# A twelve-block perceiver on one core: another step order in the L3 attention loop and at the start of the L0 cross attention

### What does this kernel compute?

```python
    x = x + _L0_xattn_ref(ctx_768, _layernorm(x, axis=-1), mask_BxS2_bk0, ...)
...
    x = x + _L3_attn_ref(_layernorm(x, axis=-1), L3_attn_q_c, L3_attn_beta, ...)
    x = x + _L3_ffn_ref(_layernorm(x, axis=-1), L3_ffn_w_gate, L3_ffn_w_up, L3_ffn_w_down)
    return x
...
    def _L0_xattn_ref(x, latents, mask, ln_x_g, ln_x_b, ln_l_g, ln_l_b, qn_g, kn_g, Wq, Wkv, Wlkv, Wo, bo):
        import jax, jax.numpy as jnp
        import numpy as np
        DIM_IN, DIM_LAT, DIM_HEAD = (192, 256, 64)
        INNER = max(DIM_LAT, DIM_IN)
        HEADS = INNER // DIM_HEAD
        SCALE = DIM_HEAD ** (-0.5)
        RMS_EPS = 1e-08
        LN_EPS = 1e-05

        def layernorm(x, g, b):
            mu = jnp.mean(x, axis=-1, keepdims=True)
            var = jnp.mean((x - mu) ** 2, axis=-1, keepdims=True)
            return (x - mu) * jax.lax.rsqrt(var + LN_EPS) * g + b

        def rmsnorm(x, gamma):
            norm = jnp.sqrt(jnp.sum(x * x, axis=-1, keepdims=True)) * x.shape[-1] ** (-0.5)
            return x / jnp.maximum(norm, RMS_EPS) * gamma
        b, n, _ = x.shape
        m = latents.shape[1]
        xn = layernorm(x, ln_x_g, ln_x_b)
        ln = layernorm(latents, ln_l_g, ln_l_b)
        q = ln @ Wq.T
        kv = jnp.concatenate([xn @ Wkv.T, ln @ Wlkv.T], axis=1)
        k, v = (kv[..., :INNER], kv[..., INNER:])
        split_heads = lambda t: t.reshape(t.shape[0], t.shape[1], HEADS, DIM_HEAD).transpose(0, 2, 1, 3)
        q, k, v = (split_heads(q), split_heads(k), split_heads(v))
        qn = rmsnorm(q, qn_g) * SCALE
        kn = rmsnorm(k, kn_g)
        attn = jnp.einsum('bhid,bhjd->bhij', qn, kn)
        full_mask = jnp.pad(mask, ((0, 0), (0, m)), constant_values=True)
        attn = jnp.where(full_mask[:, None, None, :], attn, -jnp.finfo(attn.dtype).max)
        attn = jax.nn.softmax(attn, axis=-1)
        out = jnp.einsum('bhij,bhjd->bhid', attn, v)
        out = out.transpose(0, 2, 1, 3).reshape(b, m, INNER)
        return out @ Wo.T + bo
...
    def _L3_attn_ref(x, q_c, beta, Wq, bq, Wk, bk, Wv, bv, Wo, bo):
        import jax, jax.numpy as jnp
        import numpy as np
        S, B, D, H, C = (256, 1, 256, 16, 64)
        DH = D // H

        def _xavier(key, shape):
            fan_in, fan_out = (shape[1], shape[0])
            a = float(np.sqrt(6.0 / (fan_in + fan_out)))
            return jax.random.uniform(key, shape, jnp.float32, -a, a)
        s_len, bsz, d_model = x.shape
        h, dh = (H, DH)
        c_len = q_c.shape[0]

        def proj(W, b):
            return (x @ W.T + b).reshape(s_len, bsz, h, dh).transpose(1, 2, 0, 3)
        q = proj(Wq, bq)
        k = proj(Wk, bk)
        v = proj(Wv, bv)
        qc = q_c.reshape(c_len, h, dh).transpose(1, 0, 2)
        cw = jnp.einsum('hcd,bhsd->bhcs', qc, k)
        cw = jnp.exp(cw - jnp.max(cw, axis=-1, keepdims=True))
        norm = jnp.cumsum(cw, axis=-1)
        kv = jnp.concatenate([k, v], axis=-1)
        kv_c = jnp.cumsum(cw[..., None] * kv[:, :, None, :, :], axis=3) / norm[..., None]
        k_c, v_c = (kv_c[..., :dh], kv_c[..., dh:])
        q = q / (jnp.sqrt(jnp.float32(dh)) * jnp.exp(beta)[None, :, None, None])
        sw = jax.nn.softmax(jnp.einsum('bhsd,bhcsd->bhsc', q, k_c), axis=-1)
        o = jnp.einsum('bhsc,bhcsd->bhsd', sw, v_c)
        o = o.transpose(2, 0, 1, 3).reshape(s_len, bsz, d_model)
        return o @ Wo.T + bo
...
        # in _L3_ffn_ref, for each of w_gate, w_up, w_down
        def lpbq_dequant(w):
            O, I = w.shape
            qmax = 2.0 ** (W_BITS - 1) - 1.0
            wb = w.reshape(O, I // BLOCK, BLOCK)
            s = jnp.maximum(jnp.max(jnp.abs(wb), axis=-1, keepdims=True) / qmax, 1e-12)
            wq = jnp.clip(jnp.round(wb / s), -qmax - 1.0, qmax) * s
            return wq.reshape(O, I)
```

### What does the change do?

In L3's attention a unit is spread over five steps, and each engine has its own order within a step. The reciprocals of the key sums have three buffers and the scores two (before two and three), and the turned outputs use bank 7 in place of bank 2. The weights of the last block get their scales on VectorE (largest value, scale, inverse), and GpSimd does the rest in four passes: times the inverse, add and clip above, clip below and subtract, times the scale. One set is done before the loop, and the other two in units 0 to 7, one pass per unit.

In L0's cross attention the double normalisation becomes one, with a variance term worked out for both. Engines wait for x, the constants and the weights each where they first need them; the next block's weights are requested after this block's own inputs; the squares of the queries go to ScalarE, and norms, reciprocal roots and scaling go by pairs of tiles; the two gains are applied with the copy out of PSUM; the mask bias and a large clearing are moved.

```diff
@@ begin()
-        if nxt:
-            self.load_weights(nxt, 1 - area)
-        ready = self.named(f"weights{area}_loaded"), self.loaded[area]
-        for q in (self.pe, self.dve, self.act, self.pool):
-            q.wait_ge(ready)
+        self.next, self.other = (nxt, self.areas[1 - area]), 1 - area
+        self.ready = self.named(f"weights{area}_loaded"), self.loaded[area]
+        if name != "L0_xattn":
+            self.load_next()
+            for q in (self.pe, self.dve, self.act, self.pool):
+                q.wait_ge(self.consts_ready, self.ready)
...
+    def load_next(self):
+
+        name, other = self.next[0], self.other
+        if name:
+            self.load_weights(name, other)
+        self.next_ready = self.named(f"weights{other}_loaded"), self.loaded[other]
...
@@ normalise_dve()
-        v.e.tensor_scalar(c.rstd[:, hs], c.meanvar[:, hs, 1], LN_EPS, None, ALU.add).then_inc(*v.did("variance"))
+        v.e.tensor_scalar(c.rstd[:, hs], c.meanvar[:, hs, 1], gain, shift, ALU.mult, ALU.add).then_inc(*v.did("variance"))
...
@@ l0_xattn_sp()
     sp.e.dma_start(m.last, c.dram["ctx_last"]).then_inc(*sp.did("last_rows_loaded", 16))
+    c.load_next()
...
@@ l0_xattn_pe()
-    turn_pe(c, m.q, lambda t: at("normal", TILES + t))
+    turn_pe(c, m.q, lambda t: at("normal", t))
+    pe.wait_ge(c.ready)
...
-    turn_pe(c, m.q, lambda t: at("query_gained", 0))
+    turn_pe(c, m.q, lambda t: at("query_scaled", t // 2))
...
@@ l0_xattn_act()
-    for n in (1, 3):
-        a.wait_ge(at("projected", n))
-        a.e.activation(m.q[:, 2 * n:2 * n + 2], B[4 + n], ACT.Copy).then_inc(*a.did("act_projected"))
-    turn_act(c, c.xn_features, call=1)
+    a.wait_ge(c.ready)
+    for n in range(TILES // 2):
+        a.wait_ge(at("dve_projected", n))
+        a.e.activation(c.XN[:, 2 * n:2 * n + 2], m.q[:, 2 * n:2 * n + 2], ACT.Square).then_inc(*a.did("query_squared"))
+    a.wait_ge(at("gain_ready", 0))
+    for n in range(4):
+        half, k = divmod(n, DC)
+        a.wait_ge(at("turned", 4 + n))
+        a.e.activation(c.xn_features[:, k, half * HALF:(half + 1) * HALF], B[n], ACT.Identity, scale=m.gq
+                       ).then_inc(*a.did("features"))
...
@@ l0_xattn_dve()
+    normalise_dve(c, c.X, m.q, gain=1.0 + LN_EPS, shift=LN_EPS ** 2)
+    v.wait_ge(c.consts_ready, c.ready)
+    v.e.scalar_tensor_tensor(out=m.gq, in0=c.w("qn"), scalar=L0X_DK ** -0.5, in1=c.w("kn"), op0=ALU.mult, op1=ALU.mult
+                             ).then_inc(*v.did("gain_ready"))
+    turn_dve(c, c.XT, c.w("gl"), c.w("bl"))
+    pair = lambda n: slice(2 * n, 2 * n + 2)
+    norms = lambda n: m.norm[:, n * 2 * L0X_H:(n + 1) * 2 * L0X_H]
+    for n in range(TILES // 2 + 2):
+        if n < TILES // 2:
+            v.wait_ge(at("projected", n))
+            v.e.tensor_copy(m.q[:, pair(n)], B[4 + n]).then_inc(*v.did("dve_projected"))
+        if 1 <= n <= TILES // 2:
+            v.wait_ge(at("query_squared", n - 1))
+            v.e.tensor_reduce(norms(n - 1), m.heads(c.XN[:, pair(n - 1)]), AX, ALU.add).then_inc(*v.did("dve_step"))
+            v.wait_ge(v.last())
+            v.e.tensor_scalar(norms(n - 1), norms(n - 1), 1.0 / L0X_DK, L0X_EPS ** 2, ALU.mult, ALU.max
+                              ).then_inc(*v.did("query_squares"))
+        if n >= 2:
+            q = m.heads(m.q[:, pair(n - 2)])
+            v.wait_ge(at("query_norm", n - 2))
+            v.e.tensor_tensor(q, q, each(norms(n - 2), L0X_DK), ALU.mult).then_inc(*v.did("query_scaled"))
     mask_dve(c, m)
-    normalise_dve(c, c.X, c.XN)
-    normalise_dve(c, c.XN, m.q, call=1, ready=lambda t: at("normal", t))
-    turn_dve(c, c.XT, c.w("gl"), c.w("bl"))
-    v.e.scalar_tensor_tensor(out=m.gq, in0=c.w("qn"), scalar=L0X_DK ** -0.5, in1=c.w("kn"), op0=ALU.mult, op1=ALU.mult
-                             ).then_inc(*v.did("dve_step"))
-    for n in (0, 2):
-        v.wait_ge(at("projected", n))
-        v.e.tensor_copy(m.q[:, 2 * n:2 * n + 2], B[4 + n]).then_inc(*v.did("dve_projected"))
-    v.wait_ge(v.last(), at("act_projected", 1))
-    v.e.tensor_tensor(c.XN, m.q, m.q, ALU.mult).then_inc(*v.did("dve_step"))
-    v.wait_ge(v.last())
-    v.e.tensor_reduce(m.norm, m.heads(c.XN), AX, ALU.add).then_inc(*v.did("dve_step"))
-    v.wait_ge(v.last())
-    v.e.tensor_scalar(m.norm, m.norm, 1.0 / L0X_DK, L0X_EPS ** 2, ALU.mult, ALU.max).then_inc(*v.did("query_squares"))
-    v.wait_ge(at("query_norm", 0))
-    v.e.tensor_tensor(m.heads(m.q), m.heads(m.q), each(m.norm, L0X_DK), ALU.mult).then_inc(*v.did("dve_step"))
-    v.wait_ge(v.last())
-    v.e.tensor_tensor(m.heads(m.q), m.heads(m.q), rows_of(m.gq, TILES * L0X_H), ALU.mult).then_inc(*v.did("query_gained"))
...
@@ l0_xattn_pool()
+    g.e.memset(m.spread, 0.0).then_inc(*g.did("spread_cleared"))
+    g.wait_ge(c.consts_ready)
+    normalise_pool(c)
     mask_pool(c, m)
-    normalise_pool(c)
-    normalise_pool(c, call=1)
     mhalf = c.const("mhalf")
-    g.wait_ge(at("query_squares", 0))
-    g.e.tensor_tensor(m.norm, m.norm, mhalf[:, :TILES * L0X_H], ALU.pow).then_inc(*g.did("query_norm"))
-    g.e.memset(m.spread, 0.0).then_inc(*g.did("spread_cleared"))
-    g.wait_ge(at("last_variance", 0))
-    g.e.tensor_tensor(m.last_stats[:NB, 8:9], m.last_stats[:NB, 8:9], mhalf[:NB, :1], ALU.pow).then_inc(*g.did("last_rstd"))
     rooms = [m.klat[:, TILES]] + m.own + [x1[V1:] for _, x1 in m.xt] + [x[:, 2 * DV:] for x, _ in m.xn]
     for room in rooms + [p[:, L0X_KEYS:] for p in m.p]:
         g.wait_ge(g.last())
         g.e.memset(room, 0.0).then_inc(*g.did("rooms_cleared"))
+    for n in range(TILES // 2):
+        norm = m.norm[:, n * 2 * L0X_H:(n + 1) * 2 * L0X_H]
+        g.wait_ge(at("query_squares", n))
+        g.e.tensor_tensor(norm, norm, mhalf[:, :2 * L0X_H], ALU.pow).then_inc(*g.did("query_norm"))
...
@@ l3_attn_memory()
-    m.cwT, m.rn, m.s, m.wT = rooms(2, HU * C), rooms(2, HU * C), rooms(3, HU * C), c.tmp(HU * C)
+    m.cwT, m.rn, m.s, m.wT = rooms(2, HU * C), rooms(3, HU * C), rooms(2, HU * C), c.tmp(HU * C)
...
@@
-def l3_attn_steps(weights, turn_outputs, turn_keys, turn_weights, norms, pairs, scores, outputs):
-
-    for i in range(L3A_UNITS + 3):
-        if 1 <= i <= L3A_UNITS:
-            weights(i - 1)
-        if i >= 3 and (i - 3) % DC == DC - 1:
-            turn_outputs((i - 3) // DC)
-        if i < L3A_UNITS:
-            turn_keys(i)
-        if 2 <= i < L3A_UNITS + 2:
-            turn_weights(i - 2)
-        if i < L3A_UNITS:
-            norms(i)
-        if 2 <= i < L3A_UNITS + 2:
-            pairs(i - 2)
-        if i < L3A_UNITS:
-            scores(i)
-        if 2 <= i < L3A_UNITS + 2:
-            outputs(i - 2)
+def l3_attn_step(part, u):
+
+    if 0 <= u < L3A_UNITS:
+        part(u)
...
@@ l3_attn_pe(): the parts keep their instructions, but for these waits and banks
-        pe.wait_ge(at("key_exponentials", 8 * (t // 4) + 7), at("heads_scaled", u - 3))
+        pe.wait_ge(at("key_exponentials", 8 * (t // 4) + 7), at("heads_scaled", u - 5))
...
+        pe.wait_ge(at("act_keys", u), at("inverse_norms", u - 1))
...
+        pe.wait_ge(at("masked", 2 * u + 1), at("scores_normed", u - 1), at("outputs_turned", 2 * ((u - 3) // 2) - 1))
...
+        pe.wait_ge(at("pairs_masked", 2 * u + 1), at("act_keys", min(u + 4, L3A_UNITS - 1)))
...
+    def turn_outputs(u):
+        if u % DC == DC - 1:
+            pe.wait_ge(at("heads_scaled", u), at("scores_normed", min(u + 3, L3A_UNITS - 1)))
+            for k in range(DC):
+                done = pe.e.transpose(B[7][:, k * P:(k + 1) * P], m.o[:, k * P:(k + 1) * P], c.const("eye"))
+            done.then_inc(*pe.did("heads_turned"))
+
+    for i in range(-1, L3A_UNITS + 4):
+        l3_attn_step(norms, i)
+        l3_attn_step(scores, i - 1)
+        l3_attn_step(outputs, i - 4)
+        l3_attn_step(products, i)
+        l3_attn_step(pairs, i - 3)
+        l3_attn_step(turn_keys, i + 1)
+        l3_attn_step(turn_weights, i - 2)
+        l3_attn_step(turn_outputs, i - 4)
...
@@ l3_attn_act()
+    for i in range(-1, L3A_UNITS + 2):
+        l3_attn_step(turn_keys, i + 1)
+        l3_attn_step(scores, i - 1)
+        l3_attn_step(turn_weights, i - 2)
...
@@
-DEQUANTISE_STEPS = 8
-
-
-def dequantise_dve(c, room, step):
+DEQUANTISE_STEPS = 4
+
+
+def by_block(w):
+    return w.rearrange("p (b k) -> p b k", k=L3F_BLK)
+
+
+def over_block(x):
+    return x.rearrange("p (b o) -> p b o", o=1).to_broadcast([P, x.shape[1], L3F_BLK])
+
+
+def weight_scales_dve(c, room):
 
     v = c.dve
     w, s, inv = room
-    wide = lambda x: x.rearrange("p (b o) -> p b o", o=1).to_broadcast([P, x.shape[1], L3F_BLK])
-    blocks = w.rearrange("p (b k) -> p b k", k=L3F_BLK)
-    v.wait_ge(v.last(), c.next_ready)
+    v.wait_ge(c.next_ready)
+    absmax(v, s, by_block(w)).then_inc(*v.did("dve_step"))
+    v.wait_ge(v.last())
+    v.e.tensor_scalar(s, s, 1.0 / 7.0, 1e-12, ALU.mult, ALU.max).then_inc(*v.did("dve_step"))
+    v.wait_ge(v.last())
```

(146 more changed lines are left out.)

38 lines of the change are left out of this document (7 added, 31 removed).

### Where does the old version spend its time?

The page is one execution under the profiler, slowest core; times in us unless marked ns, Lnnn a source line. Parts: engine busy times, 40 slices in busy tenths (PEclk is TensorE's granted clock), DMA queues, the critical chain, the costliest instruction groups (busy, mean ns, idle before and its releaser), DMA issues.

```text
span 3305.9 us, 45884 instructions
## 1 busy us (share of the span) xinstructions
PE 2598.3 (79%) x18381; PEld 1897.0 (57%) x18381; DVE 1819.9 (55%) x4251; ACT 1014.9 (31%) x2355; POOL 532.0 (16%) x522
## 2 busy tenths in 40 slices
PE   3899898899998887765569959999545888866593
PEld 2466646444587786452458848888324777634442
DVE  3555434466312777348411156766567777565547
ACT  1333311133210332123311135555103666332234
POOL 2222200000121001102010043333002333200000
PEclk8899999899999877887579979999857999976676
DMA  2001000222211330000276421111011111100000
GB/s 107 23 24 26 13 25 1 88 70 70 80 48 34 108 102 8 0 2 1 108 269 256 168 92 51 51 52 37 5 53 66 59 59 59 44 1 2 3 1 13
DMA packets 46964, 188.21 MB, mean 57 GB/s; under 512 B 6400, under 2 KB 20512, under 8 KB 42144
## 3 DMA queue, kind: packets, MB, share of 16 engines
q1 hardware_dynamic: 45216, 181.09, 16.0%
q0 software_dynamic: 1536, 4.20, 0.4%
HBM read 175.01 MB, written 9.18 MB: 56 GB/s over the span
## 4 chain that ended last, share of the span: by engine, by line
PE 65%; DVE 21%; ACT 7%; issue 4%; POOL 2%; DMA 1%; SPq 0%; DVEq 0%; POOLq 0%; ACTq 0%
PE bank L504 52%; DVE L_attn_scratch L3688 2%; PE bank L576 2%; PE bank L2793 2%; PE bank L514 1%; DVE stats L544 1%; ACT weights L2822 1%; PE bank L893 1%; PE bank L1933 1%; ACT L_attn_scratch L3609 1%; PE bank L3563 1%; DVE L_xattn_scratch L1883 1%; DVE L_xattn_scratch L1881 1%; PE bank L1197 1%; DVE L_xattn_parts L3180 1%
## 5 line engine op out<-in xcount | busy, mean ns | idle before, releaser
L504 PE MATMUL bank<-L_xattn_parts 128*128 128x258 f32 (+1 forms) x2304 | 414.0, 334 | 29.7 <-DVE L_xattn_parts L3180 13.7
L504 PEld LDWEIGHTS bank<-L_xattn_parts 128*128 128x128 f32 x2304 | 342.9, 192 | 84.8 <-issue 44.3
L2920 POOL TENSOR_SCALAR weights<-weights,L_xattn_scratch 128x257 f32<-128x257 f32 x256 | 234.4, 934 | 481.0 <-DVE L_xattn_scratch L2863 481.0
L504 PE MATMUL bank<-L_ffn_scratch,weights 128*128 128x512 f32 (+2 forms) x548 | 234.4, 587 | 0.0
L504 PE MATMUL bank<-L_ffn_scratch 128*128 128x128 f32 (+4 forms) x1396 | 211.2, 305 | 11.3 <-DVE L_ffn_scratch L3415 10.7
L504 PEld LDWEIGHTS bank<-L_ffn_scratch 128*128 128x128 f32 (+3 forms) x1396 | 176.6, 183 | 39.2 <-issue 17.3
L504 PE MATMUL bank<-weights,L_xattn_scratch 128*128 128x512 f32 (+2 forms) x420 | 171.5, 554 | 13.9 <-DVE L_xattn_scratch L1085 10.8
L504 PE MATMUL bank<-L_xattn_scratch 128*128 128x64 f32 (+3 forms) x928 | 162.5, 332 | 23.2 <-ACT L_xattn_scratch L942 17.0
L504 PEld LDWEIGHTS bank<-L_ffn_scratch,weights 128*128 128x128 f32 (+1 forms) x548 | 104.2, 200 | 129.7 <-issue 129.4
L2822 ACT ACTIVATE weights<-bank,L_xattn_scratch 128x257 f32<-128x257 f32 x256 | 118.3, 473 | 194.7 <-DVE L_xattn_scratch L2858 194.7
L504 PE MATMUL bank<-L_ffn_more_parts,L_ffn_parts 128*128 128x512 f32 x768 | 175.9, 392 | 0.0
(11 more groups left out here) (500 smaller groups left out, 4956.2 us busy)
## 6 DMA issues: line engine op xcount, KB each, us to landing
L_ffn_scratch<-in_s_Wgu SPq DMA_DIRECT2D x23, 2144.0 KB, 9.0
L_xattn_scratch<-in_ctx SPq DMA_DIRECT2D x54, 579.0 KB, 3.7
weights<-in_s_eW SPq DMA_DIRECT2D x32, 512.0 KB, 3.7
L_xattn_scratch<-in_ctx_twice SPq DMA_DIRECT2D x22, 579.0 KB, 3.7
XN<-in_s_eW SPq DMA_DIRECT2D x32, 256.0 KB, 2.8
L_xattn_scratch<-in_ctx SPq DMA_DIRECT2D x32, 193.0 KB, 2.4
weights<-in_ctx_twice SPq DMA_DIRECT2D x10, 579.0 KB, 3.8
weights<-in_ctx SPq DMA_DIRECT2D x10, 579.0 KB, 3.7
```

Source lines behind the costliest of these rows:

```text
L504: done = pe.e.matmul(out, lhsT=l, rhs=r, start=first and i == 0, stop=stop and i == n - 1)
L2920: g.e.tensor_scalar(p, p, total, None, ALU.mult).then_inc(*g.did("weights_divided"))
```

### What were the times without the change?

| | before |
|---|---|
| time, median of 3 | 3318.22 us (3314.63 to 3321.63) |
| profiled execution | 3307.16 us, span 3305.9 us |
| granted TensorE clock, mean | 0.861 |
| busy PE / DVE / ACT / POOL | 79% / 55% / 31% / 16% |
| chain of waits by engine | PE 65%, DVE 21%, ACT 7%, issue 4%, POOL 2%, DMA 1% |

### What was expected?

Latency was taken to set L3's period, afterwards a ring of waits (8.1 us) next to PE's 7.9 us. 3318 - 68 (L3 steps) - 2 (rounding passes, clock) - 31 (L0) = 3217 us, range 3190 to 3246.

### Faster or slower?

New time over old: 0.9653, so faster.

The changed kernel takes 3202.28 us (median of 4, 3199.91 to 3204.52), the kernel before 3316.62 us (3314.63 to 3321.63). The ratio is 0.9653, 95% interval 0.9636 to 0.967: 114 us less, faster.

What follows compares the result with a forecast made beforehand.

Steps and rivals of the forecast that it cites:

- Latency, not load, set the old period: L3 loop: 12.7 us per unit against 7.8 us of DVE and 7.9 us of PE work; nothing saturated, latency sets the period.
- A new period of 8.2 us: L3 loop: five steps per unit cut the period from 12.7 to 8.2 us, 15 x (12.7 - 8.2) = 68 us gained.
- The ring: L3 waits that stay: reciprocal 3.36 us, heads scaled, keys and weights transposed, norm matmul about 2.1; estimated 8.1 us per unit.
- Fill and drain as long as before: L3 loop: filling and emptying the deeper pipeline stay about as long as before.
- the 68 forecast: L3 attention: gain from the shorter period, 15 x (12.7 - 8.2) = 68 us.
- 2 us counted for that: L3 rounding passes moved to GpSimd, plus a somewhat higher clock in the output projection: 2 us gained together.
- The rival in the prediction: L3: GpSimd's passes delay query spreading and slow DVE, PE's order adds waits; 15 us steps, about 3325 us; slower 0.02.
- L0: 31 us: L0 cross attention: earlier start, second normalisation dropped and queries by pairs, together 31 us gained.
- 14 us earlier: L0 start: DVE begins when x lands, rstd at the constants, instead of waiting for the mask until 24.2 us.
- forecast 10: L0 queries: squares, DVE passes and GpSimd's powers, 15 us in series, leave about 5 us by pairs behind the projection.

### Why was the prediction right?

The forecast was 3217 us (3190 to 3246), faster; measured were 3202.3 us, 114 us less than before where 101 were forecast.

The main cause is the new order of steps in the L3 attention. In this loop each of 16 units passes through all engines, and VectorE inverts its key sums with one reciprocal. Before, VectorE stood still three times in each unit, for the matmul that sums the keys (norm matmul), for the exponentials and for the score matmuls, 78.3 us between the first and the last reciprocal; with a unit spread over five steps 15.2 us are left, and the stage from the first reciprocal to the output projection fell from 210.7 to 141.8 us. With the old order put back alone the kernel took 3275.5 us, 73 us more, with all three waits back. With only the L3 part of the change it took 3248.6 us.

- **Latency, not load, set the old period.** Right. 12.7 us per unit stood against 7.8 and 7.9 us of work on VectorE and TensorE. With the old order alone put back, VectorE had 6.2 us less to do than before, and the stage still took 212.9 us.
- **A new period of 8.2 us, from a ring of reciprocal, key and weight transposes and norm matmul.** The size was nearly right (7.75 us; 7.4 to 7.6 in the other executions of the same L3 code), the reason in part wrong. The ring was costed with matmul times of the old loop, at a granted clock of 0.60. In the fuller loop the clock was 0.76, the mean norm matmul fell from 1111 ns to 884, which shortens the ring (behind the first bar the total in us and the mean in ns):

```profile
L510 PE MATMUL bank<-L_attn_scratch,consts 128*128 128x512 f32 x32 | 25.3, 884 | 3.6 <-DVE L_attn_scratch L3716 1.9 <-ACT L_attn_scratch L3612 1.6
```

  VectorE is now nearly full, 52.28 us busy of 59.71 in the second half of the loop (stretch, its length, busy time of TensorE, its weight loads, VectorE, ScalarE, GpSimd, then the granted clock):

```profile
2946.09:3005.80 59.71, 47.15 (x1761) 34.55 (x1765) 52.28 (x89) 29.59 (x142) 8.79 (x9) 0.88 0.02 4
```

  Leaving the dequantisation out of the loop, 11.5 us of VectorE's busy time, shortened the stage to 130.0 us, from 136.5 to 141.8 in four executions with it. VectorE still waited 14.3 us for norm matmuls, in nine of the sixteen units, so the ring has not quite gone either. How much of the period each of the two sets is open.
- **Fill and drain as long as before.** Wrong by 5.5 us. From the last reciprocal to the output projection it was 20.0 us before and is 25.5 us after (3005.8 to 3031.3): a unit that ends two steps later takes longer to empty. Steps of 7.75 us gain 74.4 us in fifteen intervals, and less 5.5 that is the 69 us of the stage, beside the 68 forecast: two errors that cancel, so that the closeness of this term is luck.
- **The weights' rounding passes, moved to GpSimd, free VectorE of time that was mostly idle anyhow; 2 us counted for that and for a better clock in the output projection.** Right that they give little, but not for the reason named. With the passes back on VectorE the kernel took 3201.7 us, the same. VectorE is rid of 12.7 us, and its time counts in the new loop (117 us busy of 142); but a division with both inputs in SBUF (0.64 us) that meets a GpSimd pass of 5.38 us took 4.19, a scale operation from SBUF to SBUF 2.49 in place of 0.19, and in all 8 us come back. The rival in the prediction (GpSimd's passes hold up the loop until a step takes 15 us) named this mechanism and overrated it: of a unit's operations only the division was stretched, in six of the sixteen units, two of them beside a dequantising pass and four beside the spreading of the queries, which GpSimd did before too; the 3.36 us reciprocal, which reads PSUM, was not. The output projection did not gain: 25.31 us before and after.
- **L0: 31 us.** Too small; this is the largest mis-sized term. By the trace 36.4 us are gained until the latents begin. The start was taken as 14 us earlier and was 18.7: VectorE began at 5.57 us, when x had landed, and the constants, which GpSimd's first power waited for until 8.44 us, held nothing up: VectorE worked on the second half of its statistics till 9.54. The dropped second normalisation is the 6.6 us as forecast. The queries by pairs gave 11.2 us with a projection that they overlap, forecast 10; that figure also holds the squares moved to ScalarE and the gains applied with a copy. These pieces are read from the two traces, and no run takes one of them out alone. With the mask bias first and the next weights ahead again, the kernel took 3217.7 us, 15 us more; with the next block's weights ahead alone 3199.9 us, no more. So the forecast was right that VectorE waited for a transfer that stood behind 4 MB, but one remedy, moving the mask bias behind the queries, was enough.
- **The rest.** 36.4 + 68.9 = 105.3 of the 107.3 us between the two profiled executions, where the forecast has 31 + 68 + 2 = 101. The medians differ by 7 us more, since the profiled execution of before was a quick one. Executions differ by such amounts in stretches of the same code: with only the L3 part changed, one needed 11.7 us more than that of before to reach L3's first reciprocal.

On GpSimd and VectorE the Trainium skill (SBUF — State Buffer, section "SBUF: two separate sides") says that the two share one pair of ports under an exclusive lock, which is held for a whole instruction, and that VectorE contends for it in its two-port modes or, against a GpSimd instruction that reads SBUF, with two inputs from SBUF. The traces agree as to the kind of operation: begun while GpSimd ran a pass of 5.38 or 5.70 us, the division with both inputs in SBUF (0.64 to 4.19 us) and a scalar operation from SBUF to SBUF (0.19 to 2.49 us) were stretched, the reciprocal from PSUM (3.36 us) and a reduction of one SBUF input (1.74 us) were not. That the lock is held to the last moment of the instruction cannot be read here: the division ended at 2927.53 us and the pass of GpSimd, by its rough span, at 2928.29.

### What carries over to other kernels?

When the two busiest engines work for some 60% of a loop and one of them waits for several others in every turn, compare the period with the busiest engine's work per turn: the gap is what a deeper pipeline can give, less the longer emptying at the end. Moving work to GpSimd pays only for what the other engine does not lose to the shared access while GpSimd runs, so look at how long its operations with two SBUF inputs, or from SBUF to SBUF with scalars, take beside GpSimd's, and at GpSimd's long instructions first. At the start of a kernel, look at what the first operation waits for; an operation that needs a late transfer but is itself needed late belongs further back.

### What did the runs show of the hardware?

- The granted clock was higher where the same 3498 matmuls stood closer together: 0.55 in a stage of 213 us, 0.76 in one of 142, 0.85 in one of 130. The busy share does not order them, since the matmuls get shorter as the clock rises: 60%, 72%, 71%. A pipeline that hides latency made the matmuls 22 us quicker as well (124.4 to 102.3 us). But the clock also differs between executions of one code: 0.76 to 0.81 with the changed L3 code, and the higher the clock, the shorter the stage (141.8 to 136.5 us). A costing of the new loop with the old loop's matmul times is then too high.
- GpSimd took 5.38 us for a two-operation pass over 128x1536 floats with scalar operands, but 2.78 us for a tensor-by-tensor multiplication of the same size; VectorE took 0.96 us and 1.76 us for its like. The pass with scalars, the cheaper kind on VectorE, is the dearer one on GpSimd.
- TensorE stopped for 1.79 us in the middle of a group of equal small matmuls, waiting for nothing that the profile shows:

```profile
2968.56 0.75 PE L3544 MATMUL bank<-L_attn_scratch 32*32 32x16 f32 x62
2971.09 0.23 PE L3544 MATMUL bank<-L_attn_scratch 32*32 32x16 f32 x2 [1.79 <-issue]
```

  From 2946 to 3006 us there are 8 such stops ahead of three lines, 9.6 us in all, in a loop that issues about 220 matmuls per unit. Their cause was not tried.
